# A four-block Flamingo kernel: the router spread over two shared batches, twelve gather buffers, a split reload of the shared down weights, and a new order of the steps

**Trace summary.** One profiled execution on the slowest core, in us unless ns is written; L12 is line 12 of the kernel. 1 busy time (PEld: TensorE's weight loads), 2 busy tenths in 40 slices (PEclk: granted clock), 3 DMA queues, 4 the chain that ended last, 5 costly groups with the idle time before them and its releaser, 6 DMA issues.

```text
span 1301.2 us, 16484 instructions
## 1 busy us (share of the span) xinstructions
PE 1133.8 (87%) x6516; PEld 684.0 (53%) x6516; DVE 802.0 (62%) x1411; ACT 582.8 (45%) x871; POOL 165.1 (13%) x163
## 2 busy tenths in 40 slices
PE   3557779988897975997999998999999999999768
PEld 2335445555444442443444444777777777775323
DVE  5577877998877965252221221776777677773665
ACT  3754655766778564320120211555555555551110
POOL 0000000000000000005760000000000000001776
PEclk9579889999998987998999998999999999999989
DMA  8240140161031235923553002899999999974666
GB/s 324 73 162 1 33 146 1 49 227 48 1 126 66 67 99 131 358 92 138 210 204 66 1 1 98 241 301 288 315 320 296 297 273 282 276 217 170 202 211 201
DMA packets 181244, 215.03 MB, mean 165 GB/s; under 512 B 90800, under 2 KB 126256, under 8 KB 180656
## 3 DMA queue, kind: packets, MB, share of 16 engines
q1 hardware_dynamic: 170928, 180.43, 45.9%
q0 software_dynamic: 10240, 33.56, 7.7%
HBM read 125.62 MB, written 67.37 MB: 148 GB/s over the span
## 4 chain that ended last, share of the span: by engine, by line
PE 49%; DMA 5%; DVE 3%; POOL 2%; issue 2%; ACT 1%; DVEq 0%; POOLq 0%
PE banks L1338 20%; PE banks L1299 13%; PE banks L1350 9%; PE banks L1317 7%; DMA rows_mem<-expert_rows,small_u 4%; POOL rows_mem L663 2%; DVE X L1888 1%; PE banks L1280 0%; DVE arena L1851 0%; DVE arena L1822 0%; DVE arena L1825 0%; ACT arena L942 0%; DMA expert_rows<-arena 0%; DMA arena<-in_L_ffn_sw_down_dram 0%; ACT arena L939 0%
## 5 line engine op out<-in xcount | busy, mean ns | idle before, releaser
L1338 PE MATMUL banks<-rows_mem,arena 128*128 128x256 f16 (+1 forms) x2304 | 259.5, 274 | 6.5 <-DVE arena L1851 5.6
L1338 PEld LDWEIGHTS banks<-rows_mem,arena 128*128 128x128 f16 (+1 forms) x2304 | 235.5, 107 | 32.9 <-issue 7.1
L1299 PE MATMUL banks<-rowsT_mem,arena 128*128 128x512 f16 x924 | 205.3, 383 | 14.5 <-DVE arena L1720 14.5
L1299 PEld LDWEIGHTS banks<-rowsT_mem,arena 128*128 128x128 f16 x924 | 91.0, 99 | 126.3 <-DVE arena L1720 15.3
L663 POOL DMA_INDIRECT rows_mem<-expert_rows,small_u x64 | 71.2, 1112 | 546.6 <-DMA expert_rows<-arena 515.9
L1317 PE MATMUL banks<-arena 128*128 128x512 f16 x528 | 119.3, 390 | 23.8 <-DVE arena L1825 14.1
L1350 PE MATMUL banks<-arena 128*128 128x512 f16 (+1 forms) x576 | 129.8, 379 | 0.4 <-DVE arena L1871 0.4
L939 ACT ACTIVATE arena<-banks 128x512 f32<-128x512 f32 x44 | 26.1, 593 | 186.0 <-PE banks L1299 186.0
L1317 PEld LDWEIGHTS banks<-arena 128*128 128x128 f16 x528 | 52.4, 100 | 90.6 <-issue 16.3
L1822 DVE SCALAR_TENSOR_TENSOR arena<-banks,arena 128x512 f32<-128x512 f32 x44 | 30.4, 692 | 104.0 <-ACT arena L939 102.8
L1350 PEld LDWEIGHTS banks<-arena 128*128 128x128 f16 (+1 forms) x576 | 56.1, 98 | 61.9 <-issue 0.8
(11 more groups left out here) (200 smaller groups left out, 1579.2 us busy)
## 6 DMA issues: line engine op xcount, KB each, us to landing
dispatched_rows<-arena SPq DMA_DIRECT2D x4, 4096.0 KB, 15.3
expert_rows<-arena SPq DMA_DIRECT2D x32, 512.0 KB, 5.4
rows_mem<-in_L_ffn_w_gate_dram SPq DMA_DIRECT2D x16, 704.0 KB, 6.1
rows_mem<-in_L_ffn_w_up_dram SPq DMA_DIRECT2D x16, 704.0 KB, 7.5
arena<-in_L_ffn_w_gate_dram SPq DMA_DIRECT2D x16, 704.0 KB, 5.2
arena<-in_L_ffn_w_up_dram SPq DMA_DIRECT2D x16, 704.0 KB, 6.8
shared_pairs<-arena SPq DMA_DIRECT2D x3, 2816.0 KB, 24.0
rows_mem<-in_L_ffn_w_down_dram SPq DMA_DIRECT2D x16, 512.0 KB, 4.5
```

Source lines behind the costliest of these rows:

```text
L1299: last = pe.matmul(bank[4 + 2 * (c % 2) + w], wt[:, wp, j, c * P:(c + 1) * P], XRT[:, b, xp, j, :], start=(n == 0 and j == 0), stop=(n == ...
L1338: last = pe.matmul(bank[2 + c][0:fn, w * CAP:(w + 1) * CAP], wt[:, wp, j, f0:f0 + fn], erT[s][:, xp, j, :], start=(n == 0 and j == 0), sto ...
```

**Timings so far.**

| | before |
|---|---|
| median of three runs | 1307.3 us |
| profiled execution, its own time | 1302.98 us |
| its span | 1301.2 us |
| mean granted TensorE clock | 0.945 |
| PE busy | 1133.8 us (87%) |
| VectorE busy | 802.0 us (62%) |
| ScalarE busy | 582.8 us (45%) |
| GpSimd busy on the 64 gathers (line 663) | 71.2 us, 1112 ns each |
| 160 matmuls of the column spreads (line 999) | 24.1 us, median 275 ns each |
| fp32 transposes of the ints (line 1151) | mean 276 ns each |

**Task.**

```python
x = x + tanh(g_xattn[0]) * _L0_xattn_ref(_layernorm(x), fside, ctx)      # int8 gated linear pair   (a)
x = x + tanh(g_ffn[0])   * _L0_ffn_ref(_layernorm(x), w_up, w_down)      # Hadamard, ternary weights (b)
x = x + tanh(g_xattn[1]) * _L1_xattn_ref(_layernorm(x), ctx, Wq, bq, Wk, bk)   # softmax attention   (c)
x = x + tanh(g_ffn[1])   * _L1_ffn_ref(_layernorm(x), ...)               # mixture of experts        (r, s, ...)

def _L1_ffn_ref(inp, ...):               # T = 2048 rows of 512, 32 experts, 4 a row, 256 slots each
    x = w_norm * (inp * rsqrt(mean(inp * inp) + EPS))
    w_topk, sel = top_k(softmax(x @ w_router), 4)
    pos = place of each choice among those of the same expert, in order
    buf[expert, pos] = x[row]            # where pos < 256
    y = (silu(buf @ w_gate) * (buf @ w_up)) @ w_down
    out = sum over the 4 choices of w_topk * y[expert, pos]
    sh = (silu(x @ sw_gate) * (x @ sw_up)) @ sw_down          # shared expert, inner width 1408
    return inp + out + sigmoid(x @ w_shared_gate) * sh
```

**Patch.** The order strings of all five engines are new. In the shared expert, the router's matmuls go from ahead of piece 2 to ahead of piece 6 of batch 0, its vector steps are spread over pieces 5 to 9 of batch 0 and pieces 0, 4 and 5 of batch 1, and the ranking matmuls come in batch 1 after piece 2; the wait for the finished indices now stands ahead of the down product of batch 1. The gathers have twelve buffers where they had four. The reload of the shared down weights is cut in two and moved ahead of the last two stores of expert results; the inner rows of batch 3 have moved to make room for it. The spread of a column over 128 columns is a PE transpose where it was a matmul with the identity. VectorE waits for block b's up products ahead of one shared weight piece.

```diff
--- before.py
+++ after.py
@@ -39,32 +39,33 @@
     "PE": (
...
-        "c1 b2 c1 b2 c3 b2 c1 b4 c1 b1 c1 b4 c1 b1 c1 b2 c1 b3 c2 b3 c1 b1 c12"
+        "b3 a7 c1 a2 c7 b2 c1 b2 c1 b2 c2 b3 c1 b1 c1 b5 c1 b4 c1 b2 c1 b1 c1 b9 c8"
...
     "ACT": (
...
-        "r2 b2 c2 b1 r4 c1 r1 c12 s7 r2 s1 r1 s2 r2 s1 r7"
+        "b2 c1 s1 r1 b1 s1 b1 r1 s1 b2 s1 b2 r1 c1 b2 c1 b1 c1 b2 c1 b1 r7 b4 s3 c7 s2 c1 s6 r12"
...
     "DVE": (
...
-        "c1 r1 b1 r1 s1 r1 b1 r2 b1 c2 r2 s2 b1 r1 c2 b1 c9 s2 c1 s1 c1 s1 r3 s2 r1 s1 r2 s1 r1 s2 r2 s1 r3"
...
+        "b1 r2 b1 r1 b4 c3 s1 c1 s5 c1 s2 c1 s1 c1 s2 c1 r12"
...
     "SP": (
-        "c1 a1 c1 a4 c1 a1 r1 s3 c1 s7 r1 s6 r1 s12 r2"
+        "a1 c2 a3 c1 a1 r1 a1 c1 r1 s16 r1 s12 r2"
...
@@ -82,6 +83,7 @@
 NP = len(SHARED_PIECES)
 FCH = [(0, 128), (128, 128), (256, 96)]
 SLOTS = E * CAP
+NGR = 12
 MAGIC = 12582912.0
 TAB = 3 * P + E + 1 + NT * TOPK + 1
 TINY = 1e-6
@@ -276,7 +278,7 @@
         e_down = sem("e_down")
         e_y = sem("e_y")
         y_out = [sem(f"y_out{s}") for s in range(2)]
-        gathered = [sem(f"gathered{s}") for s in range(4)]
+        gathered = [sem(f"gathered{s}") for s in range(NGR)]
         combined = sem("combined")
         final_out = sem("final_out")
 
@@ -424,15 +426,16 @@
         eh = [part(15872 + 768 * s, 768).bitcast(F16).rearrange("p (a j t) -> p a j t", a=2, j=3) for s in range(2)]
         ey = [part(17408 + 1024 * s, 1024).rearrange("p (c h) -> p c h", c=2) for s in range(2)]
 
-        grow = [rows_mem[:, 512 * s:512 * (s + 1)] for s in range(4)]
-        hS2 = part(0, FSC * SEQ).bitcast(F16).rearrange("p (a j t) -> p a j t", a=2, j=FSC)
-        siluS2 = part(5632, 1024).rearrange("p (s c) -> p s c", s=2)
+        grow = [rows_mem[:, 512 * s:512 * (s + 1)] for s in range(NGR)]
+        hS2 = part(5632, FSC * SEQ).bitcast(F16).rearrange("p (a j t) -> p a j t", a=2, j=FSC)
+        siluS2 = part(11264, 1024).rearrange("p (s c) -> p s c", s=2)
 
         swg2 = rowsT_mem[:, 0:SWN].bitcast(F16).rearrange("p (a j f) -> p a j f", a=2, j=DC)
         swu2 = part(19456, SWN).bitcast(F16).rearrange("p (a j f) -> p a j f", a=2, j=DC)
         gate_back = rowsT_mem[:, 0:SWN].bitcast(F16).rearrange("p (n f) -> p n f", n=2 * DC)
         up_back = part(19456, SWN).bitcast(F16).rearrange("p (n f) -> p n f", n=2 * DC)
-        swd2 = part(6656, SWN).bitcast(F16).rearrange("p (a j h) -> p a j h", a=2, j=FSC)
+        down_back = part(0, SWN).bitcast(F16)
+        swd2 = down_back.rearrange("p (a j h) -> p a j h", a=2, j=FSC)
         assert SWN <= (BATCH - 1) * NT * D // BATCH
         EARLY = BATCH - 1
 
@@ -591,11 +594,15 @@
             for i in range(2 * DC, (E - 4) // 2):
                 two_experts(i)
             expert_dma(E - 3, 1, True)
-            for e in range(E - 4, E):
-                store_expert(e, e % 2)
-            sp.wait_ge(y_out[0], 16 * (E // 2) + 16)
-            sp.wait_ge(y_out[1], 16 * (E // 2) + 16)
-            sp.dma_start(swd2, shared_pairs[2].rearrange("p (a j h) -> p a j h", a=2, j=FSC)).then_inc(pairs_back[1], 16)
+            early = 2 * (2 * EG + ED)
+            store_expert(E - 4, 0)
+            store_expert(E - 3, 1)
+            sp.wait_ge(dn_lo, 2 * E)
+            sp.dma_start(down_back[:, 0:early], shared_pairs[2][:, 0:early]).then_inc(pairs_back[1], 16)
+            store_expert(E - 2, 0)
+            sp.wait_ge(e_down, 2 * E)
+            sp.dma_start(down_back[:, early:], shared_pairs[2][:, early:]).then_inc(pairs_back[1], 16)
+            store_expert(E - 1, 1)
             for T in range(NT):
                 sp.wait_ge(combined, TOPK * (T + 1))
                 if T >= TPB * EARLY:
@@ -658,11 +665,11 @@
             for T in range(NT):
                 for k in range(TOPK):
                     c = T * TOPK + k
-                    if c >= 4:
-                        pool.wait_ge(combined, c - 3)
+                    if c >= NGR:
+                        pool.wait_ge(combined, c - NGR + 1)
                     pool.indirect_dma_start(
-                        out=grow[c % 4], out_offset=None, in_=expert_out,
-                        in_offset=bass.IndirectOffsetOnAxis(ap=gather_at[:, c:c + 1], axis=0)).then_inc(gathered[c % 4], 16)
+                        out=grow[c % NGR], out_offset=None, in_=expert_out,
+                        in_offset=bass.IndirectOffsetOnAxis(ap=gather_at[:, c:c + 1], axis=0)).then_inc(gathered[c % NGR], 16)
 
 
 
@@ -940,9 +947,9 @@
                                    scale=1.0 / WS).then_inc(s_silu, 1)
                     wait(act, s_mul, FSC * b + c + 3)
                     act.activation(h[:, 0, c, :], silu[:, c % 2, :], ACT.Copy).then_inc(s_hi, 1)
-                    if first and c == 1:
+                    if first and c == 5:
                         gate_logits()
-                    if first and c == 2:
+                    if first and c == 7:
                         act.wait_ge(r_shift, 1)
                         act.activation(rt32, rt32, ACT.Exp, scale=1.0 / WS).then_inc(r_exp, 1)
 
@@ -996,8 +1003,7 @@
             def spread(dst, col, n):
 
                 for j in range(n):
-                    last = pe.matmul(dst[:, j * P:(j + 1) * P], col[:, j:j + 1].to_broadcast([P, P]), ident,
-                                     start=True, stop=True)
+                    last = pe.transpose(dst[:, j * P:(j + 1) * P], col[:, j:j + 1].to_broadcast([P, P]), ident)
                 return last
 
             def column(b, n, src, j):
@@ -1286,7 +1292,7 @@
 
             def shared_pe(b, first, swg=swg, swu=swu, swd=swd, hS=hS):
                 for c in range(FSC):
-                    if first and c == 2:
+                    if first and c == 6:
                         pe.wait_ge(rw_lo, 1)
                         for n in range(BATCH):
                             pe.wait_ge(rowsT_in[n], 16)
@@ -1300,16 +1306,20 @@
                                                  XRT[:, b, xp, j, :],
                                                  start=(n == 0 and j == 0), stop=(n == 2 and j == DC - 1))
                     last.then_inc(s_gu, 1)
-                    if first and c == 8:
+                    if b == 1 and c == 2:
                         pe.wait_ge(r_mask, 1)
+                        pe.wait_ge(s_added, 2 * TPB)
                         mask = rt16[4].rearrange("p t e -> p (t e)")
                         pe.matmul(bank[0], tri16[:, :], mask, start=True, stop=True)
                         pe.matmul(bank[1], ones16[:, :], mask, start=True, stop=True).then_inc(r_rank, 1)
                 wait(pe, s_h, FSC * (b + 1) + 2)
                 if first:
+                    pe.wait_ge(r_exp, 2)
+                    pe.wait_ge(r_shift, 1)
+                if b == 1:
                     pe.wait_ge(r_index, 1)
                 if isinstance(b, int) and b == EARLY:
-                    pe.wait_ge(pairs_back[1], 16)
+                    pe.wait_ge(pairs_back[1], 32)
                 for t in range(TPB):
                     wait(pe, s_added, TPB * b + t + 1)
                     for c in range(FSC):
@@ -1717,6 +1727,8 @@
                 yield
                 for n, (src, c0, cn) in enumerate(SHARED_PIECES):
                     dve.wait_ge(sw_hi, n + 1)
+                    if n == len(GATE_PIECES) - 2:
+                        dve.wait_ge(b_up, HC * BATCH)
                     dve.scalar_tensor_tensor(sw16[src][:, 1, c0:c0 + cn], stage[n % 3][:, 0:cn], WS,
                                              sw16[src][:, 0, c0:c0 + cn], ALU.mult, ALU.subtract).then_inc(sw_lo, 1)
                     yield
@@ -1830,17 +1842,20 @@
                 dve.scalar_tensor_tensor(xtile(T), bank[t][:, :], sgate[:, T:T + 1] if isinstance(T, int) else
                                          sgate[:, bass.ds(T, 1)], xtile(T), ALU.mult, ALU.add).then_inc(s_added, 1)
 
-            steps = {1: route_shift, 2: route_probs, 4: route_top, 6: route_mask, 9: route_scan, 10: route_index}
+            steps = {(0, 5): route_shift, (0, 7): route_probs, (0, 9): route_top, (1, 0): route_mask, (1, 4): route_scan,
+                     (1, 5): route_index}
             for c in range(FSC):
                 shared_inner(0, c)
-                if c in steps:
-                    steps[c]()
+                if (0, c) in steps:
+                    steps[0, c]()
             dve.wait_ge(r_xs, NT)
             for t in range(TPB):
                 shared_add(0, t)
             for b in range(1, EARLY):
                 for c in range(FSC):
                     shared_inner(b, c)
+                    if (b, c) in steps:
+                        steps[b, c]()
                 for t in range(TPB):
                     shared_add(b, t)
 
@@ -1884,8 +1899,8 @@
 
             def combine(c):
                 T = c // TOPK
-                dve.wait_ge(gathered[c % 4], 16 * (c // 4 + 1))
-                dve.scalar_tensor_tensor(xtile(T), grow[c % 4], choice_w[:, c:c + 1], xtile(T),
```

(6 more changed lines are left out.)

**Effect.** The edit cost 2.0% of the run time.

The changed kernel takes 1334.48 us (median of four runs, 1330.16 to 1337.35) against 1307.86 us before: the ratio is 1.0205, with a 95% interval of 1.0172 to 1.0238. It is 26.6 us slower, clear of the noise. The profiled execution took 1337.35 us, its span is 1335.5 us. PE is as busy as before (1135.3 us against 1133.8), so the time went into standing still. The table compares the two profiled executions; that of the changed kernel is the slowest of its four runs, that of the kernel before (1302.98 us) quicker than its median, so their spans are 34.3 us apart where the medians are 26.6.

The account below looks back on a forecast made before the run. PE, busy for 87% of the span, was taken as the bound, so only its standing still could shrink: 8 + 2.7 + 13.7 - 2 + 8 - 2, some 28 us off, gives 1279 us, range 1262 to 1294.

Parts of the forecast that it names:

- The order of blocks a to c: New step order within blocks a to c, before the shared expert: called the unknown, with no term in the sum.
- The way to a slower time: Blocks a to c: the new order ends block b 35 us later, shifting everything behind; about 1314 us, chance of slower 0.04.
- the forecast gain of 28 us: Whole kernel: terms for shared expert start, router, routing and tail, less give-backs, save some 28 us.
- The start of the shared expert: Ahead of the first shared product: weights finish before the last batch's row normalization, taking 8 of PE's 14.5 us wait.
- The router's 2.7 us: Router in the shared expert: moved to piece 6, it finds the last batch's transposed rows ready, saving 2.7 us.
- The routing gap: Batch 0, between gate/up and down products: 14.8 us falls to batch 1's 2.8, saving 12.0 us; 13.7 with the clock.
- 12 less 2: Routing: 12.0 us saved ahead of batch 0's down product, 2 us given back for vector steps delaying batch 1 pieces.
- The further 1.7 us: Batch 0's shared down product takes 28.66 in place of 30.34 us, at a clock that did not fall.
- The tail: From the gathers to the end: 64 gathers take 90 us, saving 8 us; early reload delays the first gather, back 2.
- The spreads of a column over 128 columns: Column spreads on PE: 275 ns before, the same as a transpose, so no gain.

**Why the prediction was wrong.**

The main cause of the 26.6 us is the new order of the steps: put alone into the kernel before it costs 38.6 us (1346.34 us), and the rest of the change with the old order saves 15.8 us (1292.06 us). From 1292.06 us to the changed kernel's 1334.48 there are 42.4 us, and the experiments part them: moving the router-weight split back to its old place takes 17.8 us off; moving the shared down weights behind block c's last normalization 6.9 us more; putting the last batch's row normalization between the down weights again 3.7 us more. 14.0 us remain, and no run parts them.

- **The order of blocks a to c was called the unknown and given no term in the sum.** This is the step that failed: a cost that measured 38.6 us stood at nothing, and the kernel was forecast at 1279 us. Its largest piece could be read from the diff and the trace of before: ScalarE's string begins with the split of the router weights, and SP issues the last of the loads for it only at 25.4 us, while ScalarE's first normalization starts at 15.9. ScalarE stood 24.0 us in the changed kernel. The same single step moved in the kernel before cost 20.9 us. The Trainium skill, page "TensorE: Matmul & The Clock Gate", section "Architectural detail: the array is 16× 32×32, not 1× 128×128", says that ScalarE and VectorE take their queues strictly in order. The trace agrees: the normalization, ready near 17 us, ran at 36.10, right behind the split.
- **The way to a slower time was named, with a chance of 4 in 100.** The prediction said that the order might end block b 35 us later and gave 1314 us. Block b did end 35.2 us later. The time was 1334 because the forecast gain of 28 us did not come (8 of it was put down to the new order itself, and the rest of the change saved 15.8), and because the new order cost more behind block b too: against the old order with the same rest it is 34.1 us late when block b ends and 41.5 us late at the first shared down product.
- **The start of the shared expert: too large.** The prediction took off 8 us, as the down weights come ahead of the last batch's rows. Measured from block b's end the start moved from 41.0 to 38.6 us, 2.4 us. The rows did not go away: they now stood ahead of the shared expert's first vector steps, and PE waited 8.1 us at its third piece. And the first down weight held block c's last normalization (PE waited 19.5 us there), since on both engines it stood ahead of it.
- **The router's 2.7 us was read as a wait for the transposed rows of the last batch.** It stayed at 2.8 us with the router four pieces later, and 2.2 us in the old order. It comes after 168 or 184 of the router's 192 matmuls, when the last batch's rows have been in use since the 145th. With the new order but the router left at piece 2, PE did wait for those rows, 9.9 us, and it did so right ahead of the 145th; in that run the shorter pause did not come. What the pause is no run shows.
- **The routing gap: right in mechanism, but twice too large.** The prediction had PE end batch 0's gate and up products at 579.77 us, 14.8 us ahead of the down product, and took off what exceeds the 2.8 us of batch 1. But that is the end of the tenth of eleven pieces. PE worked on the eleventh until 584.93 and stood 9.7 us, so only 6.9 us could go. The gap fell from 9.7 to 4.3 us, 5.4 us, where 12 less 2 was forecast; the search for the largest four stays in it. The scatter began 73 us later against the down product, not some 40, and still ended 60 us ahead of the first expert product. The further 1.7 us, forecast for a clock that would not fall ahead of the down product, did not come: the down product took 31.63 us, where it had taken 30.34. PE still stood 4.3 us ahead of it, and from 620 to 640 us of the span the mean granted clock was 0.83, so partly the lower of its two levels (1.2 and 2.4 GHz).
- **The tail: right.** With twelve buffers GpSimd paused only 0.30 us between two gathers, as forecast, and the 64 ran through in 90.4 us (forecast 90) where they took 101.9. The reload ahead of the last store delayed that by 4.9 us (forecast 2). Counted from the issue of the last store, the end came after 107.0 us where it came after 112.5: 5.5 us, forecast 6. The prediction had the last gather end the kernel; in the trace PE's down product ends 0.7 us behind the last addition. With GpSimd never waiting longer than 0.30 us, more buffers alone should give next to nothing; no run tried it.
- **The spreads of a column over 128 columns: right by luck.** As matmuls they were said to cost as much as the transposes that replace them, so nothing was forecast; in fact a float matmul of the spread stands in the trace as two, so PE's time for them halved, from 24.1 to 13.4 us. With the old order block b ended at 476.5 us for 475.4, so none of it showed there.

What remains open is the 14.0 us (11.3 us between the two profiled spans). With those three places put back block b's last batch still ends at 487.6 us for 476.5 in the old order; its first batch ends 4.4 us earlier, and the last batch of b alone takes 95.7 us for 85.0. Block c's batch 2 ends 27.5 us earlier there (415.9 for 443.4). That block c's steps are taken ahead of block b's is the likely reason, but it is not shown: it was not tried alone, and neither were the new strings of PE, GpSimd and SP nor the wait for block b's up products.

**What to carry to other kernels.**

When a static order changes, read the first steps of each engine's list and every place where a step that needs a load stands ahead of one that does not: each is a wait of the whole engine, and its price is the landing time less the moment when the next step was ready. Here an early wait passed through undiminished (20 us at the start, 20 us at the end of each batch), while a late one was worth only its lead over the next wait (19 us shown, 7 us gained). When a gap is read from a chain of waits, look at the engine's own timeline too: the chain can leave the engine before its work is done (14.8 us by the chain, 9.7 us of standing). Price the order as a term of its own, and time it apart from the rest of the change.

**What the runs showed of the hardware.**

- Loads that move little were late. The router weights (64 KB) took SP 8.41 us to issue, and the shared gate's 2 KB landed 9.4 us after its issue, both issued behind 3 MB of x; ScalarE could start on them only at 35.88 us. The lines are of the changed kernel's DMA view: source, KB, median us from issue to landing.

```profile
X<-in_x_dram SPq DMA_DIRECT2D x1, 3072.0 KB, 18.1
...
arena<-in_L_ffn_w_router_dram SPq DMA_DIRECT2D x1, 64.0 KB, 15.5
...
arena<-L_ffn_w_shared_gate_dram SPq DMA_DIRECT2D x1, 2.0 KB, 9.4
```

- A burst of 192 matmuls of 33 columns (the router) stops once, for 2.2 to 3.0 us, after 168 or 184 of them, with nothing awaited in the trace. Seven of the eight kernels show it, the kernel before with 2.75 us; the one in which PE waited 9.9 us for a load after 144 does not.
- A store of 512 KB took 7.65 us to land behind 2.8 MB of loads issued 3.9 to 5.5 us before it, and 2.77 us without them.
- A float32 matmul of 128 x 128 columns stands in the trace as two records, a PE transpose of the same shape as one. The groups by line and shape (busy us, mean ns, idle before), first of the kernel before, then of the changed one:

```profile
L999 PE MATMUL banks<-tab,small 128*128 128x128 f32 x160 | 24.1, 305 | 2.6 <-DVE small L1423 2.6
```

```profile
L1006 PE MATMUL banks<-tab,small 128*128 128x128 f32 x80 | 13.4, 301 | 6.8 <-DVE small L1433 6.4 <-ACT arena L708 0.3
```

The Trainium skill, page "FP8 and Floating Point Precision", section "TensorE Precision Notes", gives a true float32 matmul four passes through the array. The rows show a factor of 1.8 between the two forms (24.1 against 13.4 us); how many passes lie behind a record they do not show.
